# Loading 93 context rows in one transfer, or in two of 80 and 13 rows

## The diff under test

The rows 0 to 79 and the rows 80 to 92 are loaded by two transfers, issued one after the other where one transfer of 93 rows was issued. Each adds 16 to the same semaphore, so TensorE waits for 32. Bytes, destination and all other instructions stay as they are.

```diff
 TI = TXT + IMG
+EVEN = TI // 16 * 16
...
             if n == 0:
-                sp.dma_start(ctx_ti[:, :, :], a["ctx"][:, 0:TI, :].rearrange("b j d -> j b d")).then_inc(ctx_loaded, 16)
+                for rows in (slice(0, EVEN), slice(EVEN, TI)):
+                    sp.dma_start(ctx_ti[rows, :, :], a["ctx"][:, rows, :].rearrange("b j d -> j b d")).then_inc(ctx_loaded, 16)
...
-        pe.wait_ge(ctx_loaded, 16)
+        pe.wait_ge(ctx_loaded, 32)
```

## The computation

```python
ctx_t = context[:, :77]        # text
ctx_i = context[:, 77:93]      # image
ctx_a = context[:, 93:]        # audio, 1508 rows
q = heads(layernorm(x) @ Wq)
k, v = heads(ctx_t @ Wk), heads(ctx_t @ Wv)           # 16 heads of 64
out  = softmax(q k^T * SCALE + relative terms) v + relative values
out += softmax(q (ctx_i Wk_ip)^T * SCALE) (ctx_i Wv_ip) * (tanh(alpha) + 1)
out += softmax(q (ctx_a Wk_ap)^T * SCALE) (ctx_a Wv_ap) * (tanh(beta) + 1)
x = x + out @ Wo + bo
x = x + self_attention(layernorm(x))
x = x + experts(layernorm(x))
```

## The kernel as it stood

| | before |
|---|---|
| median of three runs | 1781.53 us |
| the profiled execution's own time | 1786.75 us |
| its span | 1784.9 us |
| TensorE busy in the span | 1602.3 us (90%) |
| VectorE busy | 1020.3 us (57%) |
| ScalarE busy | 777.5 us (44%) |
| GpSimd busy | 687.3 us (39%) |
| DMA queue, share of 16 engines | 63.2% |

### One profiled run, no edit

How to read it: one execution, slowest core, us unless ns; L and a number is a source line. 1 busy time by engine, 2 the same in 40 slices (tenths; PEclk the granted TensorE clock), 3 DMA queues, 4 the chain that set the end, 5 groups by cost and what they waited for, 6 DMA issues and landing times. The chain is left out here.

```text
span 1784.9 us, 32891 instructions
## 1 busy us (share of the span) xinstructions
PE 1602.3 (90%) x13085; PEld 1119.4 (63%) x13085; DVE 1020.3 (57%) x2370; ACT 777.5 (44%) x1322; POOL 687.3 (39%) x613
## 2 busy tenths in 40 slices
PE   0993899999999999999999999999999858889997
PEld 0652567677777777677676767777777644553544
DVE  2553355655655555565565556555554456855886
ACT  1842444444444444444444444444444322444432
POOL 0303353543535444353534445353444415410232
PEclk7995899999999999999999999999999978987999
DMA  4386697877879778798977889787886510020110
GB/s 125 147 249 171 146 177 125 169 147 146 163 141 182 139 146 152 141 164 151 180 131 145 158 146 166 142 177 130 154 158 119 86 45 13 2 72 18 54 36 24
DMA packets 631296, 229.23 MB, mean 128 GB/s; under 512 B 594617, under 2 KB 617349, under 8 KB 628839
## 3 DMA queue, kind: packets, MB, share of 16 engines
q1 hardware_dynamic: 631143, 227.12, 63.2%
HBM read 68.63 MB, written 32.58 MB: 57 GB/s over the span
## 5 line engine op out<-in xcount | busy, mean ns | idle before, releaser
L797 POOL TENSOR_TENSOR prob_l<-prob,prob_h 128x768 f16<-128x768 f32 (+1 forms) x256 | 408.6, 1618 | 663.0 <-ACT prob_h L1024 663.0
L51 PE MATMUL U_bank<-ctx_h,probT_h 128*128 128x256 f16 (+1 forms) x1536 | 420.0, 273 | 0.4 <-DMA probT_l<-prob_l 0.4
L53 PE MATMUL U_bank<-ctx_h,probT_l 128*128 128x256 f16 (+1 forms) x1536 | 419.5, 273 | 0.0
L52 PE MATMUL U_bank<-ctx_l,probT_h 128*128 128x256 f16 (+1 forms) x1536 | 419.4, 273 | 0.0
L1086 DVE TENSOR_REDUCE maxes<-S 128x1 f32<-128x512 f32 (+1 forms) x384 | 261.8, 682 | 217.7 <-PE S L53 217.4
L51 PE MATMUL S<-ctxT_h,q_fold_h 128*128 128x512 f16 (+2 forms) x1024 | 327.2, 329 | 23.2 <-ACT prob L1016 10.3
L52 PE MATMUL S<-ctxT_l,q_fold_h 128*128 128x512 f16 (+2 forms) x1024 | 336.2, 328 | 0.0
L1016 ACT ACTIVATE prob<-S,negmax 128x1508 f32<-128x1508 f32 x128 | 193.7, 1513 | 318.8 <-DVE negmax L1091 318.6
L53 PE MATMUL S<-ctxT_h,q_fold_l 128*128 128x512 f16 (+2 forms) x1024 | 316.3, 328 | 0.0
L1024 ACT ACTIVATE prob_h<-prob 128x768 f16<-128x768 f32 (+1 forms) x256 | 198.4, 829 | 0.2
L53 PEld LDWEIGHTS U_bank<-ctx_h,probT_l 128*128 128x128 f16 (+1 forms) x1536 | 150.2, 98 | 18.2
(11 more groups left out here) (353 smaller groups left out, 3063.8 us busy)
## 6 DMA issues: line engine op xcount, KB each, us to landing
ctx_nat<-in_ctx SPq DMA_DIRECT2D x16, 1408.0 KB
skew_score_scratch<-rel_ext SPq DMA_DIRECT2D x32, 280.0 KB, 2.7
expert_f<-in_w SPq DMA_DIRECT2D x24, 256.0 KB, 3.5
kt_scratch<-KT SPq DMA_DIRECT2D x4, 1488.0 KB, 11.7
KT_b<-kt_scratch SPq DMA_DIRECT2D x16, 372.0 KB, 3.8
v_scratch<-v_out SPq DMA_DIRECT2D x11, 512.0 KB, 4.6
V_b<-v_scratch SPq DMA_DIRECT2D x16, 308.0 KB
rel_q<-skew_score_scratch SPq DMA_DIRECT2D x64, 77.0 KB, 2.4
```

Of the source, the lines that this page charges most:

```text
L51: pe.matmul(out, lh, rh, start=first, stop=False)
L52: pe.matmul(out, lh, rl, start=False, stop=False)
L53: return pe.matmul(out, ll, rh, start=False, stop=last)
L797: pool.tensor_tensor(lo[:, c], prob[:, c], hi[:, c], ALU.subtract).then_inc(psplit_lo, 1)
```

## Timing with the edit

The edit saved 1.3% of the run time.

Four runs of the changed kernel gave 1751.82 to 1763.53 us, median 1758.26 us; four of the kernel before on the same chip 1777.4 to 1782.28 us, median 1781.72 us. The ratio is 0.9872 with a 95% interval of 0.9832 to 0.9912: 23.5 us less, by the interval 16 to 30 us.

The account below looks back on a forecast made before the run. The prediction took one context transfer, on about three DMA engines, to bound the first phase. Removing the wait gains 25.8 us (VectorE) to 27.3 us (TensorE): 1781.5 - 26.5 = 1755 us, range 1748 to 1763 us.

Parts of the forecast that it names:

- 93 rows lie on three DMA engines, 80 and 13 rows on many: Context load, first phase: one transfer of 93 rows uses three engines; split, 80 rows use 16 and 13 rows 13.
- the 13 rows lie on 13 engines: Second context transfer: 13 rows on 13 engines; if instead on one, they land near 25 us, time about 1763 us.
- the gain reaches the end: After the first phase: all that follows waits on it, so the time falls 26.5 us, from 1781.5 to 1755 us.
- Wk did not become the next wait: Wk load, held 30.30 us behind the slow transfer: comes soon after the context, so causes no next wait.
- 1.52 MB at 273 GB/s take 5.6 us, so the load lands near 13 us and the whole wait goes: Context load: starts near 7 us, lands before TensorE finishes x at 16.4 us, removing its 27.33 us wait.
- 25.8 to 27.3 us: First phase: least gain 25.8 us, set by VectorE, which is free last; most 27.3 us, set by TensorE.
- The 28 us given for the old load: Context load before the change: 1488 KB (1.52 MB) take 28 us at 54 GB/s.
- The small addition to the gain: TensorE, first phase: a little may be added because it begins at half clock (0.50) after idling; no time given.

## Afterwards

### Why the prediction held, and which term was mis-sized

The prediction was 1755 us with a range of 1748 to 1763; measured were 1758.26 us, so it held. Point by point:

- **The step "93 rows lie on three DMA engines, 80 and 13 rows on many" held, and it is the main cause.** Before, the DMA engines were 0.21 busy at 54 GB/s while TensorE waited 27.33 us for the 93 rows; with 80 and 13 rows they are full (share 1.13) and TensorE waits 2.08 us. The rival, that the gain comes from having two transfers, fell twice: one transfer of 96 rows took 0.9846 (0.9809 to 0.9882) of the time of the kernel before, as much gain as the change (0.9872, 0.9832 to 0.9912), and two transfers of 62 and 31 rows took 1.0108 (1.0078 to 1.0139) of it, on two engines (share 0.13) and then one (0.07). That the 13 rows lie on 13 engines was not shown by itself. The Trainium skill states the rule in "DMA: Bandwidth & Descriptors", section "Why a DMA increments its semaphore by 16 and not by 1": the engines used are the largest number up to 16 that divides the slowest dimension of both sides, and they are the lowest-numbered ones. The shares of 0.21 for 93 rows, 0.13 and 0.07 for 62 and 31, and over 1.0 for 96 agree.
- **The step "the gain reaches the end" held.** The changed kernel starts the next phase at 114.1 us instead of 138.9, a gain of 24.8 us, and needs 1645.3 us from there against 1646.0. The medians differ by 23.5 us, by the interval 16 to 30. Wk did not become the next wait, as forecast: ScalarE took it up at 24.57 us without idling.
- **The term "1.52 MB at 273 GB/s take 5.6 us, so the load lands near 13 us and the whole wait goes" was mis-sized.** The load moved at 210 to 223 GB/s with all engines busy until 14 us, then at 107 to 171, and TensorE could begin only at 18.9 us. So 2.08 us of the wait stayed, the transposes of `x` ended 0.36 us later than before (16.80 instead of 16.44 us), and the gain at the first projection was 24.9 us (48.78 - 23.89) instead of 25.8 to 27.3; the range of the prediction was wide enough to hold that. The 273 GB/s were no rate of this load but the mean of 5 to 10 us, 15 us and not 5 before the stretch that the prediction set beside it: there loads to all 128 partitions ended (407 GB/s at 5 to 6 us) and the slow one began (90 at 8 to 9 us). The 28 us given for the old load were short as well, since it ran from about 8.4 us until TensorE's start at 43.77; the gain does not rest on them.
- **What the same term left out is the second piece.** At 210 GB/s alone 1.52 MB take 7.3 us and are through at 15.7 us (an estimate), before TensorE is ready at 16.4. But behind the 80 rows, while the 13 rows (208 KB) were loaded, the engines moved only 102 to 154 GB/s from about 14.5 to 17.5 us. One transfer of 96 rows, at the same 203 to 233 GB/s, let TensorE begin at 16.90 us, almost without a wait; two transfers of 80 and 13 rows on the same chip, with the source's pieces 93 KB apart, let it begin at 18.29. Why the 13 rows were slow is open.
- **Why 80 rows move at 210 GB/s is narrowed down, not shown.** The distance in the source is not the cause: with its pieces 93 KB apart instead of 1601 KB the rate stayed at 210 to 226 GB/s. One transfer of 128 rows moved at 348, one of 96 rows at 207. That leaves how the rows lie over the partitions and over the engines (5, 6 or 8 rows on each of 16, an estimate from the counts), which no run separates. The Trainium skill, "SBUF — State Buffer", section "Door 1: The DMA port swizzle (why `[64,N]` ≈ `[32,N]`)", says that partitions 0 to 63 reach only 8 of 16 DMA ports and gives 196 GB/s for them against 328 for all 128. The order of the rates here agrees (210 GB/s for rows 0 to 79, 348 for 128); for 96 rows, which by its table of partitions reach all ports, the 207 GB/s are lower than that rule alone suggests, so how rows are laid over engines and ports is left open.
- **The small addition to the gain, because TensorE began at half clock after its idle time, did not come with the change.** Its granted clock was 0.50 of full (1.2 GHz) at the transposes of the context before and 1.00 (2.4 GHz) after, yet both took 5.22 us. In the kernels of 96 and 128 rows, where TensorE paused for half a microsecond at most, they took 3.28 and 3.75 us.

So at the first projection the late landing cost more than its wait. On one chip the first query matmul started at 23.31 us with 80 and 13 rows (source's pieces 93 KB apart), and at 20.37 us with one transfer of 96 rows. The next phase started at 119.0 and at 113.8 us, but that difference is not the load's alone: the changed kernel, on the other chip, started it at 114.1 us although its first query matmul started at 23.89. Waits for the stores of the values lie between, and whether the earlier start reaches the end is not shown.

### What to carry to other kernels

Choose the row count of a load so that it falls into 16 equal parts; three rows that nothing needs cost less than a count with few equal parts (one transfer of 96 rows was 28.5 us faster than one of 93, and two transfers of 62 and 31 were 17.5 us slower). One padded transfer also spares the wait for a small second piece: TensorE began at 16.90 us with 96 rows, at 18.29 us with 80 and 13 on the same chip. Look for a wait in which the DMA share stands at a small multiple of one sixteenth (here 0.21, 0.13 and 0.07): the rate is then set by few engines and not by bytes. And take a transfer's rate from a row of the same shape: with all engines busy, 80 rows moved at 210 GB/s, 128 rows at 348.

### What the runs showed of the hardware

- A load on few engines also holds back the loads issued behind it, though the other engines idle (share 0.21 before). Before, SyncE's issue of Wk took 30.30 us, behind one transfer of 96 rows 5.07 us; with 62 and 31 rows the issues of the context took 30.52 us and that of Wk 24.49 us. In the changed kernel the issue of Wk took 0.52 us, after the two issues of the context ahead of it had taken 4.70 us.
- The rate per engine is not fixed: two engines moved 32 GB/s together on the mean (62 and 31 rows, 20 to 40 us), between 26 and 43 in steps of 1 us, and one of them alone later 21 to 23 GB/s. No run here shows why.
- The granted clock in the rows did not tell TensorE's speed at a restart: at a granted clock of 1.00 the same 32 transposes took 5.22 us after a pause of 2.08 us and 3.28 us after next to none.
